# One core, attention and a two-of-eight expert layer: reciprocal behind the shift row, experts' weights one per chunk, setup in another order

## The chip, the cores and the metric

One Trainium2 chip; the kernel is one program on one core. The metric is the device time of one execution in microseconds (us). Three runs of the kernel before are shown, and one more execution was taken with the hardware profiler.

## What is computed

32 batches of 256 tokens with 128 channels. From a condition `c` a row of six modulation vectors is made for each batch (shift, scale and gate for two layers). Then banded attention with 16 heads of 8 channels, and a layer that sends each token to 2 of 8 experts (128 to 512 to 128, exact gelu):

```python
mod = (_silu(L0_c) @ L0_wmod).reshape(L0_c.shape[0], 6, 1, -1)
sa, ca, ga, sb, cb, gb = (mod[:, 0], mod[:, 1], mod[:, 2], mod[:, 3], mod[:, 4], mod[:, 5])
...
h = _layernorm(x, axis=-1) * (1 + ca) + sa
x = x + ga * _L0_attn_ref(h, L0_attn_Wq, L0_attn_bq, L0_attn_Wk, L0_attn_bk, L0_attn_Wv, L0_attn_bv)
h = _layernorm(x, axis=-1) * (1 + cb) + sb
x = x + gb * _L0_ffn_ref(h, L0_ffn_w_gate, L0_ffn_W1, L0_ffn_b1, L0_ffn_W2, L0_ffn_b2)
return x
```

## The kernel before, in words

The five engines each run their own instruction list, written out by hand and joined by semaphores. Stages: a setup (to about 46 us); attention with routing (to about 740); a table of steps made by VectorE; 71 expert steps of 256 rows each; a last sum and the store.

**Work in attention.** A *chunk* is two batches, 512 tokens; there are 16, counted from 0. A *group* is four heads of one batch; a chunk has `CG` = 8 of them, and `slot(it, g)` on each engine is what this engine does in the time of group G. In slot G TensorE makes the four score tiles of group G (`scores(h)`, L1427), VectorE takes their row maxima (`maxima(h)`, L1013) and writes the negated maxima into `nshift` (L1067). TensorE of the next slot adds this *shift row* to the queries (L1478, L1481), ScalarE copies the sum to `q_shift` (L1268), and the shifted scores (L1442), exponentials (L1257), masks (POOL, L763 and L765) and the product with the values (L1463) follow one and two slots later. Once per batch (every fourth group, `j == 0`) POOL adds masked sums (`head_sums`, L421 and L426), VectorE takes the reciprocal of the denominators (`rden`, L1057) and POOL forms the attention's result with it.

**What moves through memory.** Keys and queries of a chunk are made ahead, on TensorE in slots 4 and 5 of the chunk two before. ScalarE writes them to `flat`; SP stores this to `flats` and reads it back as `compact` in another layout (L500, L507); ScalarE rounds `compact` to `high` (`round_high`, L1216, in slots 0 and 2), VectorE forms the rest `low` (L868); SP stores both to `images` (L520) and reads these as `k_diag` and `q_pack` (L528, L535), from which the scores are made. The values go through `v_rows` to `v_slot` (L483, L494); the load into `v_slot` waits for TensorE's `L1536` in slot 3. All of these DMAs, the loads of `x`, and the stores and loads of the rows per batch (`x_mid`, `x_res`, `ga_all`, `cs_all`) are issued by SP in the order of its list, on one queue.

**Late loads.** In slots 6 to 13 SP's `late_load(e)` stores the padding rows of expert e to `x_expert` (L563) and loads its weights `w1`, `w2` and `b2` to `experts` (L565 to L568): 130 + 256 + 256 + 64 KB, one expert in each slot. POOL waits for all paddings in slot 15; VectorE waits for all weights behind attention.

**Setup.** SP loads the attention's weights, biases, `c` and the modulation matrix, eight loads on one semaphore `s_ld`, then `x`. ScalarE's first exponential, TensorE's transposes and VectorE wait for all eight. TensorE makes the modulation as columns (L1362) and as rows (L1366), then tokens, projections and values of chunks 0 and 1. SP takes chunk 0 through `flats`, `compact` and `images` and reads all eight groups' keys, then queries; only then come `flats` and `compact` of chunk 1, the first values, and the store of the modulation rows (L557). The tile of these rows lies where `probs` will be written, so the first exponential (G == 2) waits for this store:

```python
if isinstance(it, int) and G == 2:
    act.wait_ge(s_mod, 16)
```

## Time and profile before

| | us |
|---|---|
| median of 3 runs (lowest, highest) | 1108.02 (1107.98, 1108.72) |
| the profiled execution | 1111.1 |
| its span, first to last instruction | 1109.0 |
| first score matmul | 46.14 |
| TensorE busy, share of the span | 987.2, 89% |
| VectorE, ScalarE, POOL busy | 720.4, 681.8, 695.3 |
| mean granted TensorE clock | 0.956 |

Times in the trace count from the first instruction. `<-` in brackets names what ended an engine's idle time. PE is TensorE, DVE VectorE, ACT ScalarE, POOL GpSimd, SPq the DMA issues of SyncE.

### The profile page before, as it was taken

The page shows a single profiled execution, that of the slowest core. Times are in us where ns is not written, and L with a number is a line of the kernel's source. Part 1 is how long each engine was busy: PE and PEld are TensorE (multiplying, and loading weights), DVE is VectorE, ACT ScalarE, POOL GpSimd, SP SyncE. Part 2 cuts the span into 40 slices and gives each one's busy share as a digit, 9 for nine tenths or more (in the row PEclk, how much of TensorE's full clock was granted, in tenths as well). Part 3 has the DMA queues.
Part 4 walks back from the last instruction along what each step waited for, and adds up shares of the span by engine and source line. Part 5 has one row for each costly group of instructions (what it writes and reads, how often), then busy time and mean ns, then how long its engine had stood idle before and what let it go on. Part 6 is the DMA issues. An engine that isn't in the chain of part 4 may idle for free.

```text
span 1109.0 us, 26485 instructions
## 1 busy us (share of the span) xinstructions
PE 987.2 (89%) x7913; PEld 776.3 (70%) x7913; DVE 720.4 (65%) x2392; ACT 681.8 (61%) x1709; POOL 695.3 (63%) x972
## 2 busy tenths in 40 slices
PE   5388879999999999999999999972789999999967
PEld 2266667777777777777777777751689999988942
DVE  3365657777787777777778778756455555555525
ACT  3166757777777777777877876762346556555510
POOL 9224467777777877877877878865245555554520
PEclk9588989999999999999999999995899999999989
DMA  3779857567567576576486476111652222222148
GB/s 80 176 155 222 188 134 171 139 155 169 127 175 160 125 184 156 106 198 153 103 197 150 111 189 138 50 41 41 175 138 67 69 72 69 67 69 67 57 158 318
DMA packets 334251, 147.45 MB, mean 133 GB/s; under 512 B 212602, under 2 KB 297924, under 8 KB 334148
## 3 DMA queue, kind: packets, MB, share of 16 engines
q1 hardware_dynamic: 323012, 124.11, 47.8%
q0 software_dynamic: 8640, 17.84, 4.7%
q10 hardware_dynamic: 2496, 4.23, 1.0%
q8 instruction: 52, 0.85, 0.3%
q14 instruction: 51, 0.42, 0.1%
HBM read 80.92 MB, written 65.13 MB: 132 GB/s over the span
## 4 chain that ended last, share of the span: by engine, by line
POOL 37%; issue 31%; DMA 13%; PE 9%; SPq 4%; DVE 3%; ACT 1%; POOLq 1%; DVEq 0%; ACTq 0%
POOL x_expert L749 11%; DMA y_token<-y_out,dest 7%; POOL probs L765 6%; POOL probs L763 3%; POOL y_token L806 3%; PE pO L1595 2%; POOL o_tmp L421 2%; POOL h2f L431 2%; POOL h_rows L436 2%; DMA fin_y<-y_token 2%; POOL h2f L454 2%; POOL x_res L458 2%; POOL h2f L449 2%; DMA flats<-flat 1%; SPq L507 1%
## 5 line engine op out<-in xcount | busy, mean ns | idle before, releaser
L806 POOL DMA_INDIRECT y_token<-y_out,dest x142 | 146.5, 1032 | 142.4 <-DVE row_gate L1157 73.9
L1013 DVE TENSOR_REDUCE row_max<-pS1a 128x2 f32<-128x512 f32 x256 | 174.9, 683 | 64.2 <-PE pS1a L1430 63.1
L1013 DVE TENSOR_REDUCE row_max<-pS1b 128x2 f32<-128x512 f32 x256 | 174.4, 681 | 64.3 <-PE pS1b L1430 62.0
L763 POOL TENSOR_SCALAR_AFFINE_SELECT probs<-probs 128x512 f32<-128x512 f32 x128 | 99.2, 775 | 142.5 <-ACT probs L1257 142.1
L1257 ACT ACTIVATE probs<-pS2b 128x512 f32<-128x512 f32 x256 | 155.3, 607 | 26.0 <-PE pS2b L1442 25.8
L1257 ACT ACTIVATE probs<-pS2a 128x512 f32<-128x512 f32 x256 | 153.5, 600 | 4.5 <-DMA mod_rows<-mod_sb 4.0
L1427 PE MATMUL pS1a<-k_diag,q_pack 128*128 128x256 f32 x512 | 131.7, 339 | 21.3 <-DMA q_pack<-images 17.0
L1595 PEld LDWEIGHTS pO<-w_ring,hidT 128*128 128x128 f32 x1136 | 135.8, 192 | 16.4 <-issue 13.5
L1595 PE MATMUL pO<-w_ring,hidT 128*128 128x128 f32 x1136 | 140.9, 277 | 6.2 <-DVE y_sum L1173 6.2
L749 POOL DMA_INDIRECT x_expert<-h_rows,row_i x120 | 122.7, 1022 | 33.6 <-issue 33.6
L1463 PE MATMUL pO<-probs,v_slot 128*32 128x256 f32 x2048 | 138.9, 389 | 4.9 <-issue 4.9
L1442 PE MATMUL pS2b<-q_shift,k_diag 128*128 128x256 f32 x512 | 125.8, 327 | 6.9 <-ACT oT L1319 4.2
L1427 PEld LDWEIGHTS pS1a<-k_diag,q_pack 128*128 128x128 f32 x512 | 80.0, 194 | 67.4 <-issue 57.3
L1341 ACT ACTIVATE y_out<-y_sum,row_gate 128x128 f32<-128x128 f32 x142 | 49.2, 394 | 122.1 <-DVE y_sum L1173 122.1
L1442 PE MATMUL pS2a<-q_shift,k_diag 128*128 128x256 f32 x512 | 120.6, 317 | 2.8 <-ACT probs L1257 2.8
L1427 PE MATMUL pS1b<-k_diag,q_pack 128*128 128x256 f32 x512 | 114.1, 305 | 1.1 <-DVE row_max L1013 0.5
L1427 PEld LDWEIGHTS pS1b<-k_diag,q_pack 128*128 128x128 f32 x512 | 80.0, 193 | 22.5 <-issue 12.3
L1463 PEld LDWEIGHTS pO<-probs,v_slot 128*32 128x32 f32 x2048 | 54.0, 110 | 54.4 <-issue 19.8
L1268 ACT ACTIVATE q_shift<-pB 128x256 fp32r<-128x256 f32 x128 | 49.4, 386 | 68.9 <-PE pB L1481 68.8
L1442 PEld LDWEIGHTS pS2b<-q_shift,k_diag 128*128 128x128 f32 x512 | 80.1, 197 | 10.5 <-ACT probs L1257 5.6
L1140 DVE COPY w_ring<-experts 128x1156 f32 x71 | 54.4, 766 | 46.0 <-issue 30.6
L1442 PEld LDWEIGHTS pS2a<-q_shift,k_diag 128*128 128x128 f32 x512 | 79.8, 196 | 3.7 <-ACT probs L1257 3.3
(240 smaller groups left out, 2161.3 us busy)
## 6 DMA issues: line engine op xcount, KB each, us to landing
images<-high SPq DMA_DIRECT2D x64, 256.0 KB, 3.4
k_diag<-images SPq DMA_DIRECT2D x64, 192.0 KB
q_pack<-images SPq DMA_DIRECT2D x64, 192.0 KB
xs<-x_expert SPq DMA_DIRECT2D x71, 130.0 KB, 2.2
flats<-flat SPq DMA_DIRECT2D x32, 256.0 KB
compact<-flats SPq DMA_DIRECT2D x128, 64.0 KB, 2.6
images<-low SPq DMA_DIRECT2D x32, 256.0 KB, 2.6
fin_y<-y_token SPq DMA_DIRECT2D x16, 512.0 KB, 5.8
```

The lines of the kernel that those rows point to most:

```text
L749: pool.indirect_dma_start(x_expert[:, :], bass.IndirectOffsetOnAxis(ap=row_i[:, B % RING, k, e:e + 1], axis=0), token_rows(B)[:, e, k, :], ...
L763: pool.affine_select(out=pr[:, :, P:2 * P], in_=pr[:, :, P:2 * P], compare_op=ALU.is_ge, fill=0.0, base=0, pattern=[[0, HG], [-1, P]], cha ...
L765: pool.affine_select(out=pr[:, :, 2 * P:3 * P], in_=pr[:, :, 2 * P:3 * P], compare_op=ALU.is_ge, fill=0.0, base=-1, pattern=[[0, HG], [1, P]],
L806: pool.indirect_dma_start(y_token[:, :], bass.IndirectOffsetOnAxis(ap=dest[:, (u - 1) % SU, k:k + 1], axis=0), y_out[:, (u - 1) % 2, k, :] ...
L1013: dve.tensor_reduce(row_max[:, g % 2, h, :], pS1[h % 2][:, :].rearrange("p (k j) -> p k j", k=NBLK), AX_X, ALU.max).then_inc(s_red, 1)
L1140: dve.tensor_copy(w_ring[:, r, :], experts[:, bass.ds(e, 1), :].rearrange("p o n -> p (o n)")).then_inc(s_w, 1)
L1257: act.activation(probs[:, g % 2, h, :], pS2[h % 2][:, :], ACT.Exp).then_inc(s_exp, 1)
L1268: act.activation(q_shift[:, (g - 1) % 2, :], pB[:, 0:S], ACT.Copy).then_inc(s_qscp, 1)
L1427: pe.matmul(pS1[h % 2][:, k * S:(k + 1) * S], q_pack[:, par, s, k * P:(k + 1) * P], k_diag[:, par, h, s, :], start=(k == 0), stop=False, s ...
L1442: last = pe.matmul(pS2[h % 2][:, k * S:(k + 1) * S], k_diag[:, g2 // CG, h, g2 % CG, k * P:(k + 1) * P], q_shift[:, g % 2, :], start=True, ...
L1463: last = pe.matmul(pO[SLOT * h:SLOT * h + SLOT, 0:S], v_slot[:, g3 // CG, k, g3 % CG, h, :], probs[:, (g - 3) % 2, h, k * S:(k + 1) * S], ...
L1595: last = pe.matmul(pO[:, k * E:(k + 1) * E], hidT[:, q, c, k * P:(k + 1) * P], w, start=(c == 0), stop=(c == HC - 1))
```

## The change

Four things, all in the order of instructions and in what is waited for; the arithmetic is the same.

1. VectorE: the reciprocal `rden` comes behind the last maximum and the shift row of its slot.
2. SP: paddings and weights are apart. `pad_region` runs in slots 1, 2, 3, 6, 7, 9, 10, 11; `late_load(T - 2)` (weights alone) in slot 5 of chunks 2 to 9.
3. Setup: `x` of chunk 0, `c` and the modulation matrix come first on SP; ScalarE issues the loads of the attention's weights and biases, and the store and reads of chunk 0's query half. `s_ld` counts five loads, and `c`, `wmod` and `bv` have semaphores of their own. POOL's first power comes between its clears. The columns of the two layers have a bank and a count each, and the modulation's rows come behind the first projections.
4. SP reads keys and queries of groups 0 and 1 (`GA` = 2) first, counted on `s_first`, then those of groups 2 to 7; TensorE waits for the rest at group 2.

```diff
+            def pad_region(e):
+                sp.dma_start(x_expert[e * REGION:e * REGION + TR].rearrange("(a p) w -> p a w", p=P),
+                             pad_rows[:, :, :]).then_inc(s_pad, 16)
             def late_load(e):
-                sp.dma_start(x_expert[e * REGION:e * REGION + TR].rearrange("(a p) w -> p a w", p=P),
-                             pad_rows[:, :, :]).then_inc(s_pad, 16)
                 sp.dma_start(experts[:, e, 0:HID], w1[e]).then_inc(s_ldx, 16)
...
-                if isinstance(it, int) and it == 0 and 6 <= g < 6 + NE:
-                    late_load(g - 6)
+                if G in (1, 2, 3, 6, 7, 9, 10, 11):
+                    pad_region((1, 2, 3, 6, 7, 9, 10, 11).index(G))
...
                 if ahead and s == 5:
                     store_v(T + 2)
+                if s == 5 and 2 <= T < 2 + NE:
+                    late_load(T - 2)
...
+                if live(G, GROUPS):
+                    maxima(3)
+                    dve.wait_ge(s_red, HG * G + HG)
...
+                                             op0=ALU.mult, op1=ALU.min).then_inc(s_nm, 1)
                 if j == 0 and live(B - 2, NB):
                     dve.wait_ge(s_f2, B - 1)
                     dve.reciprocal(rden[:, b, :, :].rearrange("p k h -> p (k h)"),
                                    o_rows[:, b, :, :, D].rearrange("p k h -> p (k h)")).then_inc(s_den, 1)
-                if live(G, GROUPS):
-                    maxima(3)
-                    dve.wait_ge(s_red, HG * G + HG)
...
-                                             op0=ALU.mult, op1=ALU.min).then_inc(s_nm, 1)
...
             write_flat(0, 0)
-            write_flat(0, 1)
-            store_v(0)
             read_compact(0, 0)
-            read_compact(0, 1)
+            store_v(0)
             write_image(0, 0)
             write_image(0, 1)
-            read_keys(0, 0)
-            sp.wait_ge(s_pool0, POOL_QZERO)
-            read_queries(0, 0)
+            sp.wait_ge(s_img[0], 16 * PARTS)
+            sp.wait_ge(s_diag[0], 1)
+            for h in range(HG):
+                sp.dma_start(k_diag[SLOT * h:SLOT * h + QROWS, 0, h, 0:GA, :]..., images[0, 0, h]...).then_inc(s_first, 16)
+            sp.wait_ge(s_img[1], 16 * PARTS)
+            sp.wait_ge(s_pool0, POOL_QZERO)
+            for h in range(HG):
+                sp.dma_start(q_pack[..., 0, 0:GA, :]..., images[1, 0, h]...).then_inc(s_first, 16)
+            for h in range(HG):
+                sp.dma_start(k_diag[..., 0, h, GA:CG, :]..., images[0, 1:QUADS, h]...).then_inc(s_kd, 16)
+            for h in range(HG):
+                sp.dma_start(q_pack[..., 0, GA:CG, :]..., images[1, 1:QUADS, h]...).then_inc(s_q, 16)
...
-            act.wait_ge(s_ld, 16 * NLD)
+            for n, w in enumerate((wk, wq, wv)):
+                act.dma_start(w_nat[:, n, :], w).then_inc(s_ld, 16)
+            for n, b in enumerate((bk, bq)):
+                act.dma_start(bias_nat[n:n + 1, :], ...).then_inc(s_ld, 16)
+            act.wait_ge(s_cond, 16)
...
-            act.wait_ge(s_one, 1)
-            mark_ones(act, 0)
             normalise(0, 0, range(NT))
-            act.wait_ge(s_dve0, DVE_COLUMNS)
+            act.wait_ge(s_dve0, DVE_FIRST_COLUMNS)
             modulate(0)
             for n in range(2):
                 flatten(0, n)
+            act.wait_ge(s_flat[1], 1)
+            act.dma_start(flats[1]..., flat[:, 1, :, :]).then_inc(s_fw[1], 16)
+            act.wait_ge(s_one, 1)
+            mark_ones(act, 0)
+            act.wait_ge(s_fw[1], 16)
+            for a in range(QUADS):
+                act.dma_start(compact[rows, 1, :, :, :]..., flats[1]...).then_inc(s_cin[1], 16)
```

On VectorE, in the first slot of a steady chunk, before:

```order
L1041 TENSOR_SCALAR e_arg<-nshift 128x4x2x4
L1013 TENSOR_REDUCE row_max<-pS1a 128x2
L1057 RECIPROCAL rden<-o_rows 128x32
L1013 TENSOR_REDUCE row_max<-pS1b 128x2
L1067 SCALAR_TENSOR_TENSOR nshift<-row_max,nfloor 128x4x2
L852 SCALAR_TENSOR_TENSOR mean_off<-mean_var,rstd 128x4
```

and now:

```order
L1059 TENSOR_SCALAR e_arg<-nshift 128x4x2x4
L1031 TENSOR_REDUCE row_max<-pS1a 128x2
L1031 TENSOR_REDUCE row_max<-pS1b 128x2
L1079 SCALAR_TENSOR_TENSOR nshift<-row_max,nfloor 128x4x2
L1084 RECIPROCAL rden<-o_rows 128x32
L861 SCALAR_TENSOR_TENSOR mean_off<-mean_var,rstd 128x4
```

The reciprocal, which waits for POOL's `o_rows`, stands behind the shift row instead of ahead of the last maximum.

On SP's queue, slots 6 to 8 before (`flats` and `compact` are those of chunk 2, `experts` the weights):

```order
L563 DMA x_expert<-pad_rows 128x2x130
L565 DMA experts<-in_L_ffn_W_dram 128x512
L566 DMA experts<-in_L_ffn_W_dram 128x4x128
L568 DMA experts<-in_L_ffn_b_dram 128x128
L500 DMA flats<-flat 128x4x128
L563 DMA x_expert<-pad_rows 128x2x130
L565 DMA experts<-in_L_ffn_W_dram 128x512
L566 DMA experts<-in_L_ffn_W_dram 128x4x128
L568 DMA experts<-in_L_ffn_b_dram 128x128
L500 DMA flats<-flat 128x4x128
L507 DMA compact<-flats 32x16x32 x4
```

and now, the end of slot 5 to slot 7 of chunk 2, which is repeated to chunk 9:

```order
L482 DMA v_rows<-v_tok 128x4x128
L578 DMA experts<-in_L_ffn_W_dram 128x512
L579 DMA experts<-in_L_ffn_W_dram 128x4x128
L581 DMA experts<-in_L_ffn_b_dram 128x128
L631 DMA x_res<-in_L_attn_x_dram 128x2x128
L633 DMA ga_all<-mod_rows 128x128
L499 DMA flats<-flat 128x4x128
L621 DMA x_mid<-x_res 128x2x128
L624 DMA cs_all<-mod_rows 128x256
L499 DMA flats<-flat 128x4x128
L506 DMA compact<-flats 32x16x32 x8
```

The weights have left the slots where they came one set per slot, and stand once per chunk behind the store of the values and ahead of `flats`.

On ScalarE in the setup, before:

```order
L1193 ACTIVATE c_exp<-c_in 128x128
L410 DMA k_diag<-ones_k 1x32x64 x4
L1222 ACTIVATE xn<-x_in,mean_off,rstd 128x128 x4
L1200 ACTIVATE hT<-pPa,shiftT,scaleT 128x256 x2
L1210 ACTIVATE flat<-pPa,bias_dc 128x512
L1210 ACTIVATE flat<-pPb,bias_dc 128x512
L1222 ACTIVATE xn<-x_in,mean_off,rstd 128x128 x4
L1200 ACTIVATE hT<-pPa,shiftT,scaleT 128x256 x2
L1210 ACTIVATE flat<-pPa,bias_dc 128x512
L1216 CAST high<-compact 128x512 x2
```

and now, from `hT` of chunk 0 on:

```order
L1222 ACTIVATE hT<-pPa,shiftT,scaleT 128x256 x2
L1232 ACTIVATE flat<-pPa,bias_dc 128x512
L1232 ACTIVATE flat<-pPb,bias_dc 128x512
L1253 DMA flats<-flat 128x4x128
L414 DMA k_diag<-ones_k 1x32x64 x4
L1259 DMA compact<-flats 32x16x32 x4
L1244 ACTIVATE xn<-x_in,mean_off,rstd 128x128 x4
L1222 ACTIVATE hT<-pPa,shiftT,scaleT 128x256 x2
L1232 ACTIVATE flat<-pPa,bias_dc 128x512
L1238 CAST high<-compact 128x512 x2
```

The four rows of ones have moved behind chunk 0's projections, and the store and the four reads of the query half stand there too, ahead of chunk 1's `xn` and of `high`.

## Rows read from the trace of the kernel before

**Rows 1.** Windows: length; busy us (x count) of PE, PEld, DVE, ACT, POOL; PEclk; DMA share, GB/s
```profile
94.20:104.70 10.50, 6.32 (x42) 4.76 (x42) 4.06 (x8) 5.29 (x12) 4.33 (x6) 0.67 0.87 178
89.30:139.60 50.30, 41.97 (x367) 31.89 (x365) 30.44 (x85) 32.40 (x78) 24.20 (x41) 0.93 0.88 203
139.60:187.80 48.20, 42.98 (x376) 32.80 (x376) 32.63 (x108) 32.58 (x80) 32.35 (x49) 0.93 0.66 158
187.80:230.40 42.60, 41.10 (x377) 31.32 (x376) 32.78 (x108) 32.61 (x81) 33.00 (x51) 1.00 0.66 153
```

**Rows 2.** Timeline, ScalarE: start, length, operation, [idle before it <- what ended it]
```profile
97.67 1.06 ACT L1216 CAST high<-compact 128x512 fp32r<-128x512 f32 x1 [5.45 <-DMA compact<-flats]
...
148.09 1.06 ACT L1216 CAST high<-compact 128x512 fp32r<-128x512 f32 x1 [5.64 <-DMA compact<-flats]
...
320.71 1.08 ACT L1216 CAST high<-compact 128x512 fp32r<-128x512 f32 x1 [2.19 <-DMA compact<-flats]
```

**Rows 3.** Timeline, TensorE, behind two long pauses
```profile
99.54 0.79 PE L1442 MATMUL pS2b<-q_shift,k_diag 128*128 128x256 f32 x2 [4.18 <-ACT oT L1319]
...
100.41 0.78 PE L1427 MATMUL pS1a<-k_diag,q_pack 128*128 128x256 f32 x2
...
139.21 0.47 PE L1427 MATMUL pS1a<-k_diag,q_pack 128*128 128x256 f32 x2 [3.17 <-issue]
```

**Rows 4.** Waits, 190 to 660 us: engine and line <- releaser: us in all, times, longest
```profile
PE pB L1478 <- DVE nshift L1067: 12.3, 11, 1.1
...
ACT high L1216 <- DMA compact<-flats: 8.4, 8, 2.2
```

**Rows 5.** Timeline, VectorE, first group of chunk 8
```profile
405.27 0.35 DVE L1057 RECIPROCAL rden<-o_rows 128x32 f32<-128x32 f32 x1 [1.35 <-POOL o_rows L426]
```

**Rows 6.** Timeline, TensorE, start of groups 1 and 2 in chunks 6 and 7
```profile
321.25 0.39 PE L1478 MATMUL pB<-q_pack,ident_r 128*128 128x256 f32 x1 [1.11 <-DVE nshift L1067]
...
326.40 0.36 PE L1478 MATMUL pB<-q_pack,ident_r 128*128 128x256 f32 x1
...
364.21 0.39 PE L1478 MATMUL pB<-q_pack,ident_r 128*128 128x256 f32 x1 [1.12 <-DVE nshift L1067]
...
369.01 0.36 PE L1478 MATMUL pB<-q_pack,ident_r 128*128 128x256 f32 x1
```

**Rows 7.** Timeline, DMA issues of SP in the setup and first groups
```profile
34.18 1.78 SPq L528 DMA_DIRECT2D k_diag<-images  x4
...
46.54 5.24 SPq L507 DMA_DIRECT2D compact<-flats  x8
...
55.93 3.38 SPq L557 DMA_DIRECT2D mod_rows<-mod_sb  x1
```

**Rows 8.** Timeline, ScalarE in the setup, then one TensorE row
```profile
8.02 0.31 ACT L1193 ACTIVATE c_exp<-c_in 128x128 f32<-128x128 f32 x1 [5.97 <-DMA wmod_sb<-in_L_wmod_dram]
...
17.52 1.02 ACT L1200 ACTIVATE hT<-pPa,shiftT,scaleT 128x256 f32<-128x256 f32 x2 [2.57 <-PE pPa L1374]
...
29.03 1.08 ACT L1216 CAST high<-compact 128x512 fp32r<-128x512 f32 x1 [0.94 <-DMA compact<-flats]
...
61.05 0.60 ACT L1257 ACTIVATE probs<-pS2a 128x512 f32<-128x512 f32 x1 [3.98 <-DMA mod_rows<-mod_sb]
...
13.61 1.49 PE L1366 MATMUL pS1a<-wmod_sb,siluT 128*32 128x384 f32 x2
```

**Rows 9.** DMA of 99 to 109 us, then of 432 to 443 us
```profile
GB/s 346 291 258 163 207 174 188 210 170 192 189 180 177 209 292 344 326 232 270 293 207 115 104 92 100 119 131 211 213 203 175 181 282 329 347 371 349 351 343 332
DMA packets 5527, 2.32 MB, mean 232 GB/s; under 512 B 2298, under 2 KB 5269, under 8 KB 5527
...
DMA packets 3049, 2.45 MB, mean 223 GB/s; under 512 B 224, under 2 KB 2515, under 8 KB 3047
```

**Rows 10.** Timeline, DMA issues of SP, last groups of chunk 8
```profile
432.79 0.38 SPq L500 DMA_DIRECT2D flats<-flat  x1
...
442.37 2.56 SPq L507 DMA_DIRECT2D compact<-flats  x4
```

More of the change, by code:

```diff
@@ L690, in batch_power, with clear_keys @@
                 pool.tensor_tensor(rstd2[:, :], var_eps2[:, :], minus_half[:, 0:NBLK], ALU.pow).then_inc(s_rstd2, 1)
-            def clear_keys(par):
-                for h in range(HG):
+            def clear_keys(par, heads=range(HG)):
+                for h in heads:
                     last = pool.memset(k_diag[:, par, h, :, :].bitcast(F32).rearrange("p g i -> p (g i)"), 0.0)
-                last.then_inc(s_diag[par], 1)
-            clear_keys(0)
+                if HG - 1 in heads:
+                    last.then_inc(s_diag[par], 1)
+            clear_keys(0, (0, 1))
+            layer_power(0)
+            clear_keys(0, (2, 3))
             pool.memset(q_pack[:, 0, :, :].bitcast(F32).rearrange("p g i -> p (g i)"), 0.0).then_inc(s_pool0, 1)
-            layer_power(0)
+            layer_power(1)
             pool.memset(v_slot[:, :, :, :, :, :].rearrange("p a k g h d -> p (a k g h d)"), 0.0).then_inc(s_pool0, 1)
@@ L955, in _ @@
             layer_mean(0)
+            dve.wait_ge(s_act0, 1)
+            step(dve.tensor_scalar(c_exp[:, :], c_exp[:, :], 1.0, None, ALU.add))
+            step(dve.reciprocal(c_exp[:, :], c_exp[:, :]))
+            step(dve.tensor_tensor(c_in[:, :], c_in[:, :], c_exp[:, :], ALU.mult))
+            dve.wait_ge(s_ld, 16 * NLD)
+            free_step(dve.tensor_copy(bias_row[:, :].rearrange("n (d c) -> n d c", d=D),
+                                      bias_nat[:, :].rearrange("n (c d) -> n d c", d=D)))
+            assert dve0[0] == DVE_SILU
+            layer_offset(0)
             dve.wait_ge(s_pe0, 1)
@@ L1054, in slot @@
                     gate_inverse(B - 3)
-                if j == 0 and live(B - 2, NB):
-                    dve.wait_ge(s_f2, B - 1)
-                    dve.reciprocal(rden[:, b, :, :].rearrange("p k h -> p (k h)"),
-                                   o_rows[:, b, :, :, D].rearrange("p k h -> p (k h)")).then_inc(s_den, 1)
-                    if G >= GROUPS:
-                        result(dve, B - 2)
                 if live(G, GROUPS):
@@ L1069, in slot @@
                                              op0=ALU.mult, op1=ALU.min).then_inc(s_nm, 1)
+                if j == 0 and live(B - 2, NB):
+                    dve.wait_ge(s_f2, B - 1)
+                    dve.reciprocal(rden[:, b, :, :].rearrange("p k h -> p (k h)"),
+                                   o_rows[:, b, :, :, D].rearrange("p k h -> p (k h)")).then_inc(s_den, 1)
+                    if G >= GROUPS:
+                        result(dve, B - 2)
                 if first and s == 0:
@@ L1231, in _ @@
                 flatten(0, n)
+            act.wait_ge(s_flat[1], 1)
+            act.dma_start(flats[1].rearrange("(h d) c x -> (d c) h x", h=HG), flat[:, 1, :, :]).then_inc(s_fw[1], 16)
+            act.wait_ge(s_one, 1)
+            mark_ones(act, 0)
+            act.wait_ge(s_fw[1], 16)
+            for a in range(QUADS):
+                rows = slice(HG * D * a, HG * D * a + HG * D)
+                act.dma_start(compact[rows, 1, :, :, :].rearrange("p c g r -> p c (g r)"),
+                              flats[1][:, :, GA * R * a:GA * R * a + GA * R]).then_inc(s_cin[1], 16)
             normalise(1, 1, range(NT))
@@ L1359, in _ @@
             pe.wait_ge(s_dve0, DVE_SILU + 1)
+            pe.wait_ge(s_wmod, 16)
             for half in range(2):
                 for m in range(2):
-                    last = pe.matmul(pB[:, (2 * half + m) * NB:(2 * half + m + 1) * NB], wmod_sb[:, 3 * half + m, :],
+                    last = pe.matmul((pB, pO)[half][:, m * NB:(m + 1) * NB], wmod_sb[:, 3 * half + m, :],
                                      siluT[:, :], start=True, stop=True)
-            last.then_inc(s_pe0, 1)
-            for half in range(2):
-                last = pe.matmul(pS1[half][0:NB, 0:3 * E], siluT[:, :], wmod_sb[:, 3 * half:3 * half + 3, :].rearrange("k m e -> k (m e)"),
-                                 start=True, stop=True)
-            last.then_inc(s_pe0, 1)
+                last.then_inc(s_pe0, 1)
             def tokens(u):
@@ L1396, in _ @@
                 project(0, n)
+            for half in range(2):
+                last = pe.matmul(pS1[half][0:NB, 0:3 * E], siluT[:, :], wmod_sb[:, 3 * half:3 * half + 3, :].rearrange("k m e -> k (m e)"),
+                                 start=True, stop=True)
+            last.then_inc(s_pe0, 1)
             values(0, pS2[0])
@@ L1419, in scores @@
                 def scores(h):
-                    if s == 0 and h == 0:
+                    if G == 0 and h == 0:
+                        pe.wait_ge(s_first, 16 * 2 * HG)
+                        pe.wait_ge(s_ones[0], 16 * HG)
+                    if s == (GA if T == 0 else 0) and h == 0:
                         pe.wait_ge(s_kd, 16 * HG * (T + 1))
```

60 lines of the change are left out of this document (30 added, 30 removed).

## Prediction

> **What bounds the kernel now.** I read four views, in this order. The windows by stage first [rows 1]: from 187.8 us on, a chunk (two batches, eight groups; counted from 0, so this is chunk 3) takes 42.6 us, and so do the later ones. TensorE is busy for 41.1 of them at the full clock, so in the middle TensorE sets the pace. Chunks 1 and 2 took 50.3 and 48.2 us with the same matmuls: 98.5 us where two steady ones take 85.2, and the granted clock was 0.93.
>
> Then ScalarE's timeline, for what stood in those two chunks [rows 2]: it was idle 5.45 and 5.64 us for `compact`, the tile that SP reads back from `flats`. On TensorE [rows 3] a pause of 4.18 us follows, and the pair of matmuls behind it takes 0.78 us: half the clock. The pause of 3.17 us ahead of group 16 has a pair of 0.47 behind it: there the clock had not fallen. These are the chunks in which SP issues eight experts' weights, one expert per group, on the queue that also carries `flats` and `compact`.
>
> Third, the waits of 190 to 660 us, eleven steady chunks [rows 4]. TensorE lost 12.3 us in 11 waits for the shift row `nshift`, one of 1.1 us a chunk. VectorE's own row says why [rows 5]: in a chunk's first group the reciprocal stood 1.35 us behind POOL's sum, and the last maximum and the shift row stood behind the reciprocal. ScalarE waited 8.4 us for `compact` in 8 of the chunks. These cost almost nothing: behind the longest one (2.19 us, rows 2) the next stretch of TensorE took 5.15 us, behind a short one 4.80 [rows 6], so 0.35 us was paid and 1.84 was free. **Of that slack 1.11 is TensorE's own wait for the shift row; without it 0.73 us is left.**
>
> Last the setup [rows 7, 8]. SP is one serial chain there: key reads at 34.18, then `flats` and `compact` of chunk 1 at 46.54, values, modulation rows at 55.93, and only when these have landed may the exponentials write `probs`, at 61.05, 3.98 us after ScalarE was ready.
>
> **The change, part by part.** All sums are against the profiled execution (span 1109.0 us, 1111.1 us with what lies around it); the median of the runs is 3.1 us under it, and I take the difference over to it.
>
> *Weights out of chunks 0 and 1.* Before chunk 2's `compact` SP issued two experts' sets (0.59 MB of weights and 0.13 MB of padding rows each), 1.44 MB. Now there are two paddings, 0.26 MB. In a stretch full of those loads the transfers ran at 232 GB/s [rows 9], so 1.18 MB less is 5.1 us less, and of the wait of 5.45 some 0.35 is left, inside the slack. For chunk 3 nothing but padding that is issued ahead of the values is left, so its wait should be that of a steady chunk (8.4 / 11 = 0.8). POOL's wait at group 15 for the last padding, and TensorE's 3.17 us at group 16 for queries behind weights, go as well. The two chunks then take what steady ones do, less the shift row's wait: 2 x (42.6 - 1.1) = 83.0, with 0.4 for what is left of the `compact` waits 83.4. **98.5 - 83.4 = 15.1 us gained.** The paddings in groups 1 to 3 and 6, 7 lie ahead of key and query reads; 0.13 MB each is 0.6 us, five are 2.8 us on a queue. I cost them at nothing, for TensorE showed no wait for the reads of chunk 1; if that cover is too thin they cost up to those 2.8.
>
> *Reciprocal behind the shift row.* VectorE's last maximum needs only TensorE's product, which was ready. TensorE's 1.11 us goes in each of the 11 chunks from 3 to 13: 12.3 us, if nothing takes its place. POOL's use of the reciprocal comes behind two mask steps and doesn't notice.
>
> *Weights, one expert a chunk, chunks 2 to 9.* Three DMAs, 0.59 MB, now stand behind the values' store and ahead of `flats`, in the busy stretch of the chunk. `flats` is issued at 432.79, and SP can issue `compact`, which waits for it, only at 442.37 [rows 10]: 9.6 us for 0.26 MB, so it queues, and what is put ahead of it delays it by its own time. That time is not in the trace. From below: the end of the window with the weights ran at up to 350 GB/s, 1.7 us; from above, the steady stretch's 223 GB/s with a tenth for its gaps, 2.95 us [rows 9]. I take 2.0, nearer to the end whose rows are the weights' own. The wait of chunk n becomes w + 2.0, of which 0.73 is free. The waits in the first groups of chunks 3 to 10 sum to 8.4 - 1.7 = 6.7, the 1.7 being in chunk 12. Cost: 6.7 + 8 x (2.0 - 0.73) = 16.9. Against it stands the shift row's 8 x 1.11 = 8.9 and the 0.35 that was already paid: **7.7 us lost in these chunks.** In chunks 11 to 13 the gain is 3.3 less 1.0 for the one wait of 1.7: **2.3 gained.**
>
> The Trainium skill, "DMA: Bandwidth & Descriptors", Specifications, gives HBM to one core as some 358 GB/s. By that the weights take 1.65 us, and the sum would be 2.8 us better; the trace's mean of 232 in a full window is well under it.
>
> *Setup.* The first modulation product no longer waits for eight loads: I estimate the exponential of `c` at 4.3 instead of 8.02 [rows 8], as `c_in` is second on its queue. Two wide products of some 1.4 us each (one is in rows 8) go behind the projections, so `hT` starts at 4.3 + (17.52 - 8.02) - 2.8 = 11.0 instead of 17.52. From there to where it was ready for the rounding `high`, ScalarE took 29.03 - 0.94 - 17.52 = 10.6 us. Now it also issues nine DMAs itself (flats, four rows of ones, four parts of `compact`): at 5.24 / 8 = 0.66 us each [rows 7] 5.9 us. So `high` starts at 11.0 + 10.6 + 5.9 = 27.5 instead of 29.03. **1.5 us gained**, not the 6.5 that `hT` gains. The first two groups' reads (eight DMAs of 48 KB) let TensorE begin some 8 us earlier, at about 38, but groups 0 and 1 were never the bound: ScalarE's rounding of chunk 1 and the modulation rows come at the end of the same SP chain, which moves with the key reads by 1.5. From below 0 (eight more DMAs in the chain), from above 4.4 us, if the small first reads also let the rest of the queue drain earlier.
>
> The Trainium skill, "DMA: Bandwidth & Descriptors", Bandwidth, speaks against splitting the reads: it measures 64 KB transfers (issued from GpSimd) at 138 GB/s. By that the eight small reads of 0.39 MB take 2.8 us where 200 GB/s gives 1.9, and the sum would be 0.9 worse. No row here shows reads of that size alone.
>
> **Sum:** -1.5 - 15.1 + 7.7 - 2.3 = -11.2 us. Median 1108.0 - 11.2 = **1096.8**. A measurement of this kernel tells about 0.2% (2.2 us) from no change, so "same" is 1105.8 to 1110.2.
>
> **Rivals.**
> *The weights hide in steady chunks.* If `flats` doesn't really stand behind them, the eight chunks cost only 2.6 (the parts over 0.73 of the four longer waits there) and gain 9.3: 6.7 gained instead of 7.7 lost, 1082.4. For it: SP's issues in the stretch are stretched by a full queue in any case. Against: 9.6 us from `flats` to `compact`. 0.12.
> *The setup gives more.* With 4.4 to 6.5 instead of 1.5: 1093.9 to 1091.8. For it: both queues work at once. 0.13.
> *The stalls of chunks 1 and 2 stay in part.* If five paddings cost their 2.8 and `compact` of chunk 2 still comes 3 us late: 1102.6. 0.15.
> *Slower: the clock falls once a chunk.* ScalarE's wait becomes w + 2.95, 3.8 on average, and TensorE's pause 3.1; where that is long enough the clock falls. The pause of 4.18 brought half clock, 3.17 did not [rows 3], and the group with the first took 10.5 us at a clock of 0.67 [rows 1]: 4.8 of its own, 4.2 of pause and 1.5 more. At 3.1 + 1.5 = 4.6 a chunk the eight cost 36.8 - 9.3 = 27.5 instead of 7.7, and the result is 1116.6. It decides from a loss of 3.8 us a chunk on, where I count 16.9 / 8 = 2.1. 0.06.
> *The reciprocal brings nothing*, because the next wait (ScalarE's rounding, or POOL's rows for the transposes one group on) ends as late: then chunks 1, 2 and 11 to 13 lose 1.1 each, 5.5 together, and the eight lose nothing more, since there the rounding sets the end already: 1102.3. 0.04.
> My forecast, with its own spread of about 5 us from the bounds of the weights' time (-2.4 to +7.6): 0.50.
>
> Range: 1086 to 1105. It leaves out the hidden weights and the fallen clock. Faster 0.88 (all but the clock, and the bad end of the forecast), same 0.06, slower 0.06.
>
> **What would show it.** Right: chunks 1 and 2 at 41.5 to 42 us; no wait of ScalarE for `compact` over 1.5 us in chunks 1 and 2; waits of 2 to 4 us in chunks 3 to 10; TensorE's waits for `nshift` gone; chunks 11 to 13 near 41.5; the first score at about 38 us but the first exponential only at about 59.5. Wrong: waits for `compact` unchanged at 0.8 (the first rival), the exponentials before 57 (the second), waits over 5 us with TensorE rows at half clock.

## The result, and the profile after

The changed kernel takes 1121.71 us (median of 4 runs, 1117.77 to 1132.42) against 1108.37 us for the kernel before (4 runs): a ratio of 1.0139, 95% interval 1.0109 to 1.0169. It is slower by 13 us where I forecast 11 us faster. All rows below are from its profiled execution, 1123.45 us with a span of 1121.7, so the two traces to compare differ by 12.7 us. Of all the executions below one was in a slower state of the chip (1121.29 us, of the kernel of *Setup left out*), and no ratio counts it.

I cut both spans at the same instruction of every group, the first matmul of the shifted queries, and set the stages beside what the terms of my sum would have made of them. "Slot 8" is the start of that matmul in the slot of group 8, chunk 1's first.

| stage (us) | before | forecast | after | forecast missed by |
|---|---|---|---|---|
| to slot 8 | 89.3 | 87.8 | 96.2 | 8.4 |
| chunks 1, 2 | 98.5 | 83.4 | 85.9 | 2.5 |
| chunks 3 to 10 | 341.2 | 348.9 | 355.7 | 6.8 |
| chunks 11 to 13 | 127.8 | 125.5 | 127.5 | 2.0 |
| from chunk 14 on | 452.2 | 452.2 | 456.4 | 4.2 |

Windows of the changed kernel by chunk, columns as in rows 1: chunks 1, 2, 3, 5 and 8.

```profile
96.20:140.10 43.90, 41.39 (x367) 31.48 (x365) 30.49 (x85) 32.22 (x78) 22.92 (x39) 0.96 0.67 148
140.10:182.10 42.00, 40.96 (x376) 31.26 (x376) 33.55 (x108) 32.45 (x81) 33.08 (x51) 1.00 0.70 155
182.10:226.50 44.40, 42.36 (x377) 32.66 (x376) 33.17 (x108) 32.64 (x81) 33.41 (x51) 0.96 0.69 158
271.20:317.40 46.20, 42.45 (x376) 31.90 (x376) 33.42 (x108) 32.64 (x81) 33.29 (x51) 0.96 0.68 157
404.60:448.90 44.30, 41.03 (x376) 31.31 (x376) 33.51 (x108) 32.39 (x81) 33.38 (x51) 1.00 0.71 164
```

Chunks 1 and 2 are mended against [rows 1], as meant. But of chunks 3 to 10, some 42.6 us each before, all but chunk 7 now take 44.3 to 46.2 with the same matmuls. The waits of 190 to 660 us (columns as in rows 4) say where:

```profile
ACT high L1238 <- DMA compact<-flats: 28.1, 10, 4.2
...
PE pO L1527 <- ACT oT L1348: 21.2, 10, 3.5
```

The waits of `pB` for `nshift` that led the list [rows 4] are gone, and in their place the one wait of ScalarE for `compact` has grown from 8.4 to 28.1 us, and TensorE stands 21.2 us behind what ScalarE does next, the copy `oT`. ScalarE's timeline in chunks 3, 5 and 8, against [rows 2]:

```profile
187.50 1.06 ACT L1238 CAST high<-compact 128x512 fp32r<-128x512 f32 x1 [2.50 <-DMA compact<-flats]
...
278.28 1.06 ACT L1238 CAST high<-compact 128x512 fp32r<-128x512 f32 x1 [4.20 <-DMA compact<-flats]
...
411.10 1.06 ACT L1238 CAST high<-compact 128x512 fp32r<-128x512 f32 x1 [3.61 <-DMA compact<-flats]
```

And TensorE behind the last two of them:

```profile
280.15 0.44 PE L1527 MATMUL pO<-ident,h_rows 128*128 128x128 f32 x2 [3.50 <-ACT oT L1348]
...
282.13 0.80 PE L1475 MATMUL pS2b<-q_shift,k_diag 128*128 128x256 f32 x2
...
412.97 0.44 PE L1527 MATMUL pO<-ident,h_rows 128*128 128x128 f32 x2 [2.91 <-ACT oT L1348]
...
414.95 0.50 PE L1475 MATMUL pS2b<-q_shift,k_diag 128*128 128x256 f32 x2
```

Two microseconds behind the pause of 3.50 us the same pair takes 0.80 us instead of 0.5: TensorE is at its lower level, 1.2 of 2.4 GHz, and the window has a clock of 0.96. Behind the pause of 2.91 it is not. The clock fell in this way once in each of chunks 3 to 6 (windows at 0.96) and in none of 7 to 10 (1.00). In chunk 3 it was down right behind a pause of only 1.80 us:

```profile
189.37 0.67 PE L1527 MATMUL pO<-ident,h_rows 128*128 128x128 f32 x2 [1.80 <-ACT oT L1348]
189.69 0.78 PE L1475 MATMUL pS2b<-q_shift,k_diag 128*128 128x256 f32 x2
```

The setup. VectorE, POOL and ScalarE up to the first exponential:

```profile
6.99 5.18 DVE L970 COPY bias_row<-bias_nat 2x128 f32<-2x128 f32 x1 [0.17 <-DMA bias_nat<-in_L_attn_bq_dram]
7.19 4.98 DVE L861 SCALAR_TENSOR_TENSOR mean_off<-mean_var,rstd 128x4 f32<-128x4 f32 x1
...
6.81 3.54 POOL L709 MEMSET k_diag<- 128x2048 f32 x2
10.30 1.79 POOL L716 MEMSET q_pack<- 128x2048 f32 x1
...
12.23 1.65 ACT L1244 ACTIVATE xn<-x_in,mean_off,rstd 128x128 f32<-128x128 f32 x4 [7.45 <-DVE mean_off L861]
16.11 1.02 ACT L1222 ACTIVATE hT<-pPa,shiftT,scaleT 128x256 f32<-128x256 f32 x2 [2.23 <-PE pPa L1400]
...
24.81 2.73 ACTq L1259 DMA_DIRECT2D compact<-flats  x4
27.65 1.65 ACT L1244 ACTIVATE xn<-x_in,mean_off,rstd 128x128 f32<-128x128 f32 x4 [5.96 <-issue]
...
34.27 2.08 ACT L1238 CAST high<-compact 128x512 fp32r<-128x512 f32 x2
...
67.08 0.60 ACT L1286 ACTIVATE probs<-pS2a 128x512 f32<-128x512 f32 x1 [7.39 <-DMA mod_rows<-mod_sb]
```

Against [rows 8]: a copy of 2 x 128 numbers takes 5.18 us and ends with POOL's memsets, at 12.17 and 12.09; `hT` gains 1.4 us, not 6.5; `high` is 5.2 us later instead of 1.5 earlier; the first exponential 6.0 later. SP's queue, against [rows 7]:

```profile
38.82 1.84 SPq L546 DMA_DIRECT2D k_diag<-images  x4
...
52.25 5.23 SPq L506 DMA_DIRECT2D compact<-flats  x8
...
62.20 3.37 SPq L567 DMA_DIRECT2D mod_rows<-mod_sb  x1
```

Key reads are 4.6 us late, chunk 1's `compact` 5.7, the modulation rows 6.3. TensorE's first score did come 2.1 us earlier (44.07 against 46.14), and bought nothing. TensorE at chunk 1's projections, and then the same pair in the kernel before:

```profile
29.34 1.12 PE L1400 MATMUL pPa<-ident,xn 128*128 128x128 f32 x4 [5.27 <-ACT xn L1244]
...
31.57 2.08 PE L1416 MATMUL pPa<-hT,w_dc 128*128 128x512 f32 x2 [0.80 <-ACT hT L1222]
```

```profile
26.24 1.12 PE L1390 MATMUL pPa<-hT,w_dc 128*128 128x512 f32 x2 [0.90 <-ACT hT L1200]
```

### The profile page after: what moved, and what is told of

It is laid out like the page before. It is cut to its first block, busy times and chain, and to the rows that moved or that the text cites. A ratio compares the mean times of both kernels' runs of the same rounds, so it can differ in the third digit from the quotient of the medians.

```text
span 1121.7 us, 26497 instructions
## 1 busy us (share of the span) xinstructions
PE 994.5 (89%) x7913; PEld 780.6 (70%) x7913; DVE 730.8 (65%) x2392; ACT 680.7 (61%) x1709; POOL 698.7 (62%) x972
## 4 chain that ended last, share of the span: by engine, by line
POOL 38%; issue 33%; DMA 13%; PE 7%; SPq 3%; DVE 3%; ACT 1%; POOLq 1%; ACTq 1%; DVEq 0%
POOL x_expert L766 11%; DMA y_token<-y_out,dest 8%; POOL probs L782 6%; POOL probs L780 3%; POOL y_token L823 3%; POOL o_tmp L425 2%; POOL h2f L435 2%; POOL h_rows L440 2%; DMA fin_y<-y_token 2%; POOL h2f L458 2%; POOL x_res L462 2%; POOL h2f L453 1%; DMA flats<-flat 1%; PE pS1a L1638 1%; POOL o_rows L430 1%
## 5 line engine op out<-in xcount | busy, mean ns | idle before, releaser
L780 POOL TENSOR_SCALAR_AFFINE_SELECT probs<-probs 128x512 f32<-128x512 f32 x128 | 101.5, 793 | 150.7 <-ACT probs L1286 150.3
L1460 PE MATMUL pS1a<-k_diag,q_pack 128*128 128x256 f32 x512 | 132.4, 341 | 13.4 <-DMA q_pack<-images 7.5
L1460 PEld LDWEIGHTS pS1b<-k_diag,q_pack 128*128 128x128 f32 x512 | 80.8, 195 | 22.2 <-issue 12.3
```

The lines of the kernel that those rows point to most:

```text
L780: pool.affine_select(out=pr[:, :, P:2 * P], in_=pr[:, :, P:2 * P], compare_op=ALU.is_ge, fill=0.0, base=0, pattern=[[0, HG], [-1, P]], cha ...
L1460: pe.matmul(pS1[h % 2][:, k * S:(k + 1) * S], q_pack[:, par, s, k * P:(k + 1) * P], k_diag[:, par, h, s, :], start=(k == 0), stop=False, s ...
```

## The experiments

My theory after this: four effects that add up, each in its own stage, the setup (+7 to 9 us), the shift row (a small gain), the stalls of chunks 1 and 2 (gone), and weights ahead of `flats` in slot 5 (a large loss). The rivals: that some of these exist only together, or that a chunk has no room for the weights anywhere. Each ratio is to the kernel before, run in turn on the same chip.

### One part at a time

**Reciprocal alone.** The kernel before, with one move in VectorE's slot:

```diff
-                if j == 0 and live(B - 2, NB):
-                    dve.wait_ge(s_f2, B - 1)
-                    dve.reciprocal(rden[:, b, :, :]...)
...
+                if j == 0 and live(B - 2, NB):
+                    dve.wait_ge(s_f2, B - 1)
+                    dve.reciprocal(rden[:, b, :, :]...)
```

> The kernel before with the reciprocal of the denominators alone moved behind the shift row. Theory A (the change's four parts add up, and the chunk's second interval has two ends that lie close together): the score matmul of slot 2 waits no more for nshift, but the rounding's wait for compact takes its place. In the changed kernel the first two slot intervals came to 8.6 us plus that wait, in the kernel before to 10.4, so a wait of 1.8 us eats all of it, and the waits measured in the changed kernel's chunks without weights were 1.4 to 2.2. So the time moves by -4 to 0 us, 1104.5 to 1108.5, and the waits for nshift are gone from TensorE's list. Rival B (the waits for compact stay as the kernel before shows them, 0 to 1.7 and 0.8 in the mean, and the row ahead is worth 1.0 us in each of 11 chunks): 1096 to 1099.

1103.39 us, ratio 0.9954 (0.9936 to 0.9972): a gain of 5 us, one more than the most that theory A gave and far from rival B. The waits of 190 to 660 us, against [rows 4]:

```profile
ACT high L1216 <- DMA compact<-flats: 12.6, 10, 2.1
...
PE pB L1478 <- DVE nshift L1061: 1.4, 5, 0.3
```

The waits for `nshift` fell from 12.3 to 1.4 us, and those for `compact` rose from 8.4 to 12.6, with no byte more on any queue. I take it that a shorter chunk comes sooner to `compact`; no run tests this by itself. A steady chunk is 41.9 to 42.1 us where `compact` is in time, so **the shift row is worth 0.6 to 0.7 us a chunk, not 1.1**. What ends in its place I have not located.

**Loads alone.** The kernel before, with the changed places of paddings and weights:

```diff
-                if isinstance(it, int) and it == 0 and 6 <= g < 6 + NE:
-                    late_load(g - 6)
+                if G in (1, 2, 3, 6, 7, 9, 10, 11):
+                    pad_region((1, 2, 3, 6, 7, 9, 10, 11).index(G))
...
+                if s == 5 and 2 <= T < 2 + NE:
+                    late_load(T - 2)
```

> The kernel before with the experts' loads alone moved: paddings in groups 1 to 11, an expert's weights in slot 5 of each of chunks 2 to 9. Theory A: chunks 1 and 2 get short as in the changed kernel (98.5 to 86 us, -12.5), and chunks 3 to 10 longer by the 14.5 us of the changed kernel or, where the shift row's wait is still in front, by up to 8.9 us more; 1110 to 1119. Rival B (the loads cost nothing in chunks 3 to 10 by themselves, and what was lost there in the changed kernel came from its other parts, the setup's or the reciprocal's place): 1096. First look: the periods of chunks 3 to 10 beside 42.6 us.

1116.69 us, ratio 1.0075 (1.0050 to 1.0100), inside theory A; chunks 1 and 2 took 88.3 us (-10.2), chunks 3 to 10 361.1 (+19.9). The profiled execution is the slowest of the six (1121.46 us), so the stage's loss may be on the high side. The loads lose by themselves.

**Setup alone.** The kernel before, with all of the change that lies ahead of the loop, and TensorE's waits for the first two groups; its core:

```diff
-            clear_keys(0)
-            pool.memset(q_pack[:, 0, :, :]...)
-            layer_power(0)
+            clear_keys(0, (0, 1))
+            layer_power(0)
+            clear_keys(0, (2, 3))
+            pool.memset(q_pack[:, 0, :, :]...)
...
+            act.dma_start(flats[1]...).then_inc(s_fw[1], 16)
+            mark_ones(act, 0)
...
+                act.dma_start(compact[rows, 1, :, :, :]...).then_inc(s_cin[1], 16)
...
-            read_keys(0, 0)
-            read_queries(0, 0)
+            for h in range(HG):
+                sp.dma_start(k_diag[SLOT * h:SLOT * h + QROWS, 0, h, 0:GA, :]..., images[0, 0, h]...).then_inc(s_first, 16)
...
+                sp.dma_start(k_diag[SLOT * h:SLOT * h + QROWS, 0, h, GA:CG, :]..., images[0, 1:QUADS, h]...).then_inc(s_kd, 16)
...
```

> The kernel before with the changed setup alone (orders of all engines ahead of the loop, first two groups' keys and queries first). Theory A: the whole of the +6.9 us that the changed kernel has by its slot 8 is the setup's, none of it comes back later: 1115 to 1117, with VectorE's copy of the bias row and its mean for xn again ending with POOL's memsets near 12.2 us, the first exponential near 67 and slot 3 near 70. Rival B (the setup by itself is no slower, and slot 8 came late for the loads of groups 1 and 2, the paddings): slot 8 within 1 us of 89.3, 1107 to 1109.

1116.45 us, ratio 1.0085 (1.0065 to 1.0105): theory A. Slot 8 at 95.4, the copy of `bias_row` 5.31 us long, the first exponential at 66.4. One part of it fell: in the profile chunks 1 and 2 gave 2.3 us of the 6.1 back, where theory A had none coming back.

**Setup left out.** The first two edits, reciprocal and loads, together, on the kernel before's setup.

> The changed kernel without its setup: the setup of the kernel before, the reciprocal moved, the experts' loads as changed, the weights in slot 5. It differs from the run e4_reclate3 in one line's place, slot 5 and not 3. Theory A (the parts add up; slot 5 costs what slot 3 doesn't): chunks 3 to 10 at 353 to 357 us as in the changed kernel against 337.5 with slot 3, and 1107 to 1113. Rival B (slot 5 costs this only together with the changed setup): chunks 3 to 10 under 345 and 1095 to 1100.

1111.39 us, ratio 1.0014 (0.9982 to 1.0045), theory A, chunks 3 to 10 at 354.6 us. The three parts alone multiply to 0.9954 x 1.0075 x 1.0085 = 1.0114, inside the interval of the whole change.

### The place of the weights

The same kernel with one line's place changed, slot 3 for slot 5:

```diff
+                if s == 3 and 2 <= T < 2 + NE:
+                    late_load(T - 2)
...
-                if s == 5 and 2 <= T < 2 + NE:
-                    late_load(T - 2)
```

> The kernel before, its setup kept, with the reciprocal moved and the paddings in groups 1 to 11, and an expert's weights in slot 3 instead of slot 5 of chunks 2 to 9, ahead of the read of the values, where the DMA engines stand still in the trace. Theory A (it is the place of the weights ahead of flats and compact that costs, not their being read in the loop): chunks 1 and 2 as in the changed kernel (-12.6), chunks 3 to 10 near those of the kernel before (-2 to +3), no setup loss: 1093 to 1099. Rival B (a chunk has no room for 590 KB anywhere; values or queries come late by as much as compact did): chunks 3 to 10 again +14, 1110.

1093.22 us, ratio 0.9867 (0.9846 to 0.9888), theory A: 15 us faster than before. Chunks 3 to 10 took 337.5 us, as in the kernel with only the reciprocal moved (337.9): **in slot 3 the same 0.59 MB a chunk cost nothing**. SP's issues round the start of chunk 8, with the weights in slot 5 (chunk from 394.5) and then in slot 3 (from 385.1):

```profile
388.36 1.01 SPq L500 DMA_DIRECT2D flats<-flat  x1
...
396.38 5.23 SPq L507 DMA_DIRECT2D compact<-flats  x8
```

```profile
376.21 0.38 SPq L500 DMA_DIRECT2D flats<-flat  x1
...
385.78 5.24 SPq L507 DMA_DIRECT2D compact<-flats  x8
...
398.90 0.57 SPq L571 DMA_DIRECT2D experts<-in_L_ffn_b_dram  x1
403.77 3.30 SPq L494 DMA_DIRECT2D v_slot<-v_rows  x2
```

Counted from the chunk's start `flats` is issued at -6.1 instead of -8.9, and `compact` at +1.9 instead of +0.7; ScalarE's wait is 3.35 instead of 2.12. In slot 3 SP has nothing to send until the values' turn 4 us later, and the weights fill just that gap: with them in slot 5 the DMA share there is 0.21 (409.0 to 415.5 us), with them in slot 3 it is 0.56 (398.0 to 403.7).

Bytes or issues? `w1` in slot 3, `w2` and `b2` in slot 5:

```diff
                 if s == 3 and 2 <= T < 2 + NE:
-                    late_load(T - 2)
+                    late_first(T - 2)
...
+                if s == 5 and 2 <= T < 2 + NE:
+                    late_second(T - 2)
```

> The run e4_reclate3 with an expert's weights divided: w1 (256 KB) in slot 3, w2 and b2 (320 KB of the 576) in slot 5. Theory A (the bytes that stand ahead of the flats and of compact in the DMA engines are what costs, at the rate of the trace's large transfers, some 225 GB/s: 1.4 us a chunk instead of 2.6, less the slack of a chunk): about half or less of the loss of slot 5, chunks 3 to 10 at 340 to 346 us against 337.5 and 353 to 357, and 1095 to 1101. Rival B (the issues on SyncE's queue in slot 5, or the moment, cost, not the bytes): two of three issues and so two thirds or all of the loss, 349 to 357 us, 1105 to 1112.

1100.61 us, ratio 0.9925 (0.9894 to 0.9957), chunks 3 to 10 at 343.4 us: theory A. The eight waits for `compact` sum to 8.9 us with nothing in slot 5, 16.1 with 0.33 MB, 24.3 with 0.59 MB: 0.90 and 1.93 us a chunk, 364 and 306 GB/s. Two of the three issues brought 0.47 of the delay and 0.56 of the bytes: it goes by bytes rather than by issues, as far as one profile of each can tell. I had taken 2.0. By the Trainium skill's page "DMA: Bandwidth & Descriptors", Specifications (some 358 GB/s from HBM to a core), I estimate 0.92 us for the half and 1.65 for the whole; the half agrees with it, and the whole measured a sixth more time.

### What stands in the setup

Each of the next three is the kernel with the changed setup alone, with one edit. Without it that kernel had ratio 1.0085, slot 8 at 95.4 and the first exponential at 66.37. The kernel before took 1110.79 us on the chip of these runs, not 1108.29, so the expected times are to be read as ratios to 1108.3.

**The copy behind POOL's memsets.** `bias_row` by another operation:

```diff
-            free_step(dve.tensor_copy(bias_row..., bias_nat...))
+            nat = bias_nat[:, :].rearrange("n (c d) -> n d c", d=D)
+            free_step(dve.scalar_tensor_tensor(out=bias_row..., in0=nat, scalar=1.0,
+                                               in1=nat, op0=ALU.mult, op1=ALU.max))
```

> The changed setup alone, as in the run e3_setup, but VectorE makes bias_row by a scalar_tensor_tensor (the larger of b and b) instead of a copy. Theory A (a VectorE copy from and to SBUF cannot run beside POOL's memsets, while an operation of the form of mean_off can: the one at 13.11 us of the kernel before took 0.16 us in the middle of a memset of v_slot): bias_row under 0.6 us at about 7, mean_off behind it at once, xn near 7.7 instead of 12.2, hT near 11.5, and all that follows up to 4.5 us earlier, 1111.5 to 1114. Rival B (what VectorE waits for there is a transfer or a semaphore that the profile doesn't name, or the memsets hold up every VectorE operation on SBUF): bias_row again ends with the memsets near 12.2, 1116.

1115.99 us, ratio 1.0039 (1.0019 to 1.0060) where theory A's range is 1.0029 to 1.0051, and clear of the 1.0065 to 1.0105 that the setup alone has; slot 8 at 91.1. VectorE and ScalarE:

```profile
6.82 0.38 DVE L966 SCALAR_TENSOR_TENSOR bias_row<-bias_nat 2x128 f32<-2x128 f32 x1
7.13 0.14 DVE L856 SCALAR_TENSOR_TENSOR mean_off<-mean_var,rstd 128x4 f32<-128x4 f32 x1
...
7.31 1.65 ACT L1240 ACTIVATE xn<-x_in,mean_off,rstd 128x128 f32<-128x128 f32 x4 [2.54 <-DVE mean_off L856]
11.13 1.02 ACT L1218 ACTIVATE hT<-pPa,shiftT,scaleT 128x256 f32<-128x256 f32 x2 [2.18 <-PE pPa L1396]
```

With the same data, waits and memsets the 5.3 us are gone, and `hT` is at 11.1, where I had forecast it. So it was the form of the instruction beside POOL's memsets, theory A. The Trainium skill, "SBUF — State Buffer", Who interferes with whom, has the rule: VectorE and GpSimd share one pair of ports under an exclusive lock, a `copy` may use it, and who comes second is blocked until the instruction is through. The trace agrees on the lock, but the copy was held over three memsets in a row (6.81 to 12.09), not until the end of the one that was running.

**ScalarE's DMA issues**, given back to SP ahead of `store_v` (and `mark_ones` behind it):

```diff
             write_flat(0, 0)
+            write_flat(0, 1)
             read_compact(0, 0)
+            read_compact(0, 1)
             store_v(0)
+            sp.wait_ge(s_one, 1)
+            mark_ones(sp, 0)
...
-            act.wait_ge(s_flat[1], 1)
-            act.dma_start(flats[1]..., flat[:, 1, :, :]).then_inc(s_fw[1], 16)
...
```

> The changed setup alone, as in the run e3_setup, but chunk 0's second flats write, the ones and the second compact reads are issued by SyncE's queue again, as in the kernel before, instead of by ScalarE. Theory A (ScalarE's 5.9 us of issues stand ahead of xn and hT of chunk 1, and with them of the first rounding): xn of chunk 1 near 22 instead of 27.6, its projections at 1.1 us and not 2.1, the first rounding near 29 instead of 34.3, the queue behind it 4 to 5 us earlier, 1111 to 1113. Rival B (the first rounding waits for the transfers of compact, which come no earlier, or later with one queue): first rounding past 32, 1115 to 1117.

1116.04 us, ratio 1.0052 (1.0029 to 1.0074): between theory A (1.0024 to 1.0042) and rival B (from 1.0060). The interval reaches both, and overlaps the 1.0065 to 1.0105 without the edit, so the gain in time is not shown. The trace decides: the steps of theory A are there (`xn` at 21.59, chunk 1's projections at 1.1 us, slot 8 at 92.7), the first rounding even earlier than said, 7.0 us before its 34.24 in the setup alone, where rival B had it past 32:

```profile
27.24 1.08 ACT L1237 CAST high<-compact 128x512 fp32r<-128x512 f32 x1
```

**The modulation rows**, which the first exponential waits for, sent 14 us earlier:

```diff
             load_x_at(2, 0)
+            sp.wait_ge(s_dve0, DVE_ROWS)
+            sp.dma_start(mod_rows, mod_sb[:, :, :]).then_inc(s_mod, 16)
             for n in range(2):
                 read_compact(1, n)
...
-            sp.wait_ge(s_dve0, DVE_ROWS)
-            sp.dma_start(mod_rows, mod_sb[:, :, :]).then_inc(s_mod, 16)
```

> The changed setup alone, as in the run e3_setup, but the write of mod_rows, which the first exponential waits for, is issued ahead of chunk 1's reads of compact on SyncE's queue, where that queue waits in the trace for the flats to land (47.5 to 52.2 us), instead of behind the load of the values at 62.2. Theory A (what the earlier first scores gain is lost at this wait, and slots 1 to 8 stand behind it): the first exponential near 60 instead of 67, slot 8 near 89 instead of 95.4, 1109 to 1111. Rival B (the name in the row is only the last of several, and the exponential waits for the scores or for the values): first exponential still past 65, 1115 to 1117.

1118.30 us, ratio 1.0066 (1.0042 to 1.0091). Theory A was right on the wait and wrong on what it is worth:

```profile
59.59 0.60 ACT L1281 ACTIVATE probs<-pS2a 128x512 f32<-128x512 f32 x1
```

The first exponential waits no more, 6.8 us earlier, but slot 8 came only at 91.8, chunks 1 and 2 took 2.6 us more, and the ratio is rival B's. SP's chain of chunk 1 (`compact` at 52.06, as at 52.13 without the edit) did not move.

**All three edits, in the whole changed kernel with the weights in slot 3 instead of 5:**

> The whole change with all of its parts, mended by four edits: the write of mod_rows ahead of chunk 1's compact reads, bias_row by scalar_tensor_tensor, no DMA issued by ScalarE behind the columns, and an expert's weights read in slot 3 instead of slot 5. If the losses found so far add up, this is the 1093 us of the run e4_reclate3, less what an earlier start of slot 8 gives (near 80 to 84 us instead of 88.7): 1085 to 1089. If slot 8 is bound by something that none of the edits touch (chunk 1's images and keys), it stays near 88 and the time near 1093.

1094.61 us, ratio 0.9848 (0.9820 to 0.9877). Slot 8 came at 84.3, just past the end of what was expected, and the ratio is 0.2 to 0.6% over the one expected (0.979 to 0.983); its interval also holds the 0.9867 of the kernel with the old setup, so the times don't show that the mended setup is worth anything. Against that kernel the profiled execution lost 2.2 us more in chunks 1 and 2, and 6.7 from chunk 14 on; but it took 1099.14 us, 4.5 over the median, so the 6.7 don't explain the ratio.

**The first two groups' reads undone in that kernel** (8 reads of keys and queries instead of 16):

```diff
-            for h in range(HG):
-                sp.dma_start(k_diag[SLOT * h:SLOT * h + QROWS, 0, h, 0:GA, :]..., images[0, 0, h]...).then_inc(s_first, 16)
...
+            read_keys(0, 0)
+            sp.wait_ge(s_pool0, POOL_QZERO)
+            read_queries(0, 0)
```

> The run e8_all with the keys and queries of chunk 0 read whole again, 8 issues instead of 16. Theory A (the second 8 issues stand ahead of chunk 1's flats on SyncE's queue, and what slots 1 and 2 gain by the first two groups is lost at slots 3 to 8): first score 2 to 4 us later than in e8_all, chunk 1's compact reads 3 us earlier, slot 8 between 81 and 84 instead of 84.3, 1092 to 1095. Rival B (the split is worth what it was made for): slot 8 at 86 or later, 1096 to 1098.

1088.62 us, ratio 0.9832 (0.9800 to 0.9864), the lowest of all and under theory A's range. The first score came 6.4 us later (41.84 against 35.42, where theory A had 2 to 4), slot 3 1.9 us later, and slot 8 1.5 us earlier (82.8, as in theory A); chunk 1's `compact` was issued at 42.14 instead of 43.48, 1.3 us earlier where theory A had 3. Rival B fell in the trace; the two intervals of the ratios overlap, so of the time it is only shown that the split gains nothing beyond the noise.

**The old setup with the modulation rows sent early:**

> The run e4_reclate3 with the write of mod_rows issued ahead of chunk 1's reads of compact. In e5_mod this brought the first exponential 6.8 us earlier, and slot 8 3.6 us, of which 2.5 were lost again in chunks 1 and 2. Here the first exponential waits only 2.8 us in the profile of the kernel before. Theory A (slot 8 stands behind chunk 1's compact reads and what follows on SyncE's queue): slot 8 between 86 and 88.7, 1091 to 1093. Rival B (it adds to what is saved): slot 8 near 85.5, 1089 to 1090.

1092.30 us, ratio 0.9842 (0.9817 to 0.9868), which also holds the 0.9867 without the edit. The time is theory A's, the way there isn't: slot 8 came at 84.6, earlier than both theories had it, and 3.3 us of that were lost in chunks 1 and 2 (88.9 against 85.6).

## Why the prediction was wrong

**Weights in chunks 3 to 10, forecast +7.7, measured +14.5.** The delay was right: 2.0 us a chunk, measured 1.9 to 2.1. The steps that failed are the clock, put at nothing, and the waits that were already there. In chunks 7 to 10 the period is 40.7 us plus the wait, for waits of 1.82, 3.61, 3.79 and 3.64 us, within 0.1. In chunks 3 to 6 it is 0.9 to 1.3 us over this line, 4.5 together, and these are the four with a clock of 0.96. The kernel of *Setup left out* says the same: chunks 3, 4, 5 and 7 lie on the line at a clock of 1.00, and 6, 8, 9 and 10, at 0.96, lie 1.1 to 1.2 over it. The forecast's own rival, a clock that falls once a chunk, was real in four chunks of eight, and the four cost 4.5 us where it had priced all eight at 27.5 - 7.7 = 19.8. Its condition failed too. I kept the clock out of the sum because the pause I counted, 2.1 us a chunk, lay under the 3.17 us that had left the clock up; here the clock fell behind pauses of 1.80, 2.36, 3.50 and 2.00 us in chunks 3 to 6 and stayed up behind 2.91, 3.08 and 2.93 in chunks 8 to 10, so the length of the pause alone doesn't decide. Second, the waits sum to 25.3 us where I had 22.7: with the reciprocal alone they are 8.3 in eight chunks against the 6.7 before, and the delay was 0.1 a chunk more. The shift row was mis-sized as well (0.6 to 0.7 us a chunk, not 1.11), but here that cancels, as the slack was worked out from it: 1.84 less 0.65 leaves 1.2 us of a wait free, not 0.73. Together 4.5 + 2.6 = 7.1, against 6.8 missed.

**Setup, forecast -1.5, measured +6.9 at slot 8.** Two steps failed, and a smaller term was left out. "`hT` starts at 11.0" left out what VectorE's moved copy now runs beside: in the kernel before it began at 10.18 and ended at 10.65, with POOL's memset (10.57), so nothing was to be seen; moved to 6.99 it has 5 us of memsets ahead of it, and so has `mean_off` in its queue. That is 5.1 us (`hT` at 16.11, forecast 11.0), and the edit that changed the copy's form alone put `hT` at 11.1. Second, ScalarE's nine issues were counted (5.9 us), but as a delay of `high` alone; they stand ahead of `xn` of chunk 1, and TensorE then paused 5.27 us and did chunk 1's projections at half clock (2.08 us a pair, 1.12 before). From `hT` to `high` it took 18.2 us where I had summed 16.5: 1.7 more, which with the 5.1 is the whole miss at `high` (34.27 against 27.5). The run without the issues had `high` 7.0 us earlier. A smaller term is the eight more issues of the split reads, which the sum had at nothing: the end of SP's chain sets slots 3 to 8, from the key reads to chunk 1's `compact` it took 13.4 us where it was 12.4, and with the split undone slot 8 came 1.5 us earlier. That the split would bring nothing was right.

**Chunks 1 and 2, forecast -15.1, measured -12.6.** The stalls went as said. The rest is 0.4 to 0.5 a chunk of the shift row and a wait of 2.58 us for `compact` in chunk 1, where I had left 0.35; chunk 1 also has a clock of 0.96, where I had it at full.

**Chunks 11 to 13, forecast -2.3, measured -0.3.** The shift row again, and waits for `compact` of 2.23, 1.44 and 1.55 us, where before only chunk 12 waited; no weights stand ahead of these, and why chunk 11's is so long is open. With the reciprocal alone they gained 1.3, without the setup 1.1.

**The rivals.** I had given the slower side to one mechanism alone, and no case in which two terms miss together. They did, by 8.4 and 6.8 us. Either of the two, alone and set against the 11.2 forecast, would still have left a gain.

**Open.** From chunk 14 on, where no edit reaches, the profiled executions took 452.2 to 458.9 us. The changed kernel had 456.4; its 4.2 us are spread, 1.8 over the 71 expert steps, 1.2 behind them and 1.0 ahead of them, and their cause is not known. Nor is it settled why the clock fell in some chunks and not in others (in *Setup left out* it stayed up behind a pause of 3.02 us in chunk 3 and fell in chunk 9, after one of 2.11), nor why chunks 1 and 2 take back part of an earlier slot 8.

## What to carry to other kernels

A transfer moved off a crowded place needs a place where its queue is empty: look for the stretch in which the DMA share is low (0.21 here) and the issuing engine waits for something else, and put it there; here two slots made 17 us of difference in chunks 3 to 10 for the same bytes. When an edit removes one wait in a loop, price it by the next wait and not by its own length. In a setup, moving work earlier changes what runs beside it: list for each moved instruction what the other engines do in its new place, and what stands behind a DMA issue on a compute engine.
